# Transposes of x, q, k and output rows by DMA instead of TensorE in a fused attention and feed-forward kernel

## What was changed

x rows, k heads, q heads (the first time, before the shift) and output rows are transposed by DMA from SBUF to SBUF, issued in order from SyncE's queue. The second transpose of q, with the shift, stays on TensorE. `qT` and `kT` are laid out by sequence, and their image part is padded from 36 to 48 columns. Consumers wait for a landing where they waited for a copy. In VectorE's order q's subtraction moves ahead of the norm of x, and in SyncE's order the store of a unit comes behind the transposes.

```diff
+IMG_PAD = 48
+RUN = TXT + IMG_PAD
-        qT = [sb(f"qT{i}", [P, NPT, 2 * SEQ], F16) for i in range(2)]
-        kT = [sb(f"kT{i}", [P, NPT, 2 * SEQ], F16) for i in range(2)]
+        qT = [sb(f"qT{i}", [P, 2, NPT, RUN], F16) for i in range(2)]
+        kT = [sb(f"kT{i}", [P, 2, NPT, RUN], F16) for i in range(2)]
...
+            def turn_rows(n, u, src, dst, s_lo, s_free, s_done):
+                sp.wait_ge(s_lo, at(n, 2, 2))
+                sp.sem_inc(s_turn, 1)
+                if later(n, 1):
+                    sp.wait_ge(s_free, at(plus(n, -1), 2, 2))
+                sp.sem_inc(s_turn, 1)
+                sp.dma_start_transpose(dst[:, :, :, :].rearrange("p c t n -> p (c t) n"),
+                                       src[:, :, 0:3 * P].rearrange("p c n -> p (c n)")).then_inc(s_done[u], 16)
+
+            def turn_heads(n, u, src, dst, s_done):
+                if later(n, 2):
+                    sp.wait_ge(s_st, at(plus(n, -2), TILES, TILES))
+                sp.sem_inc(s_turn, 1)
+                sp.dma_start_transpose(dst[u][:, :, :, 0:TXT].rearrange("p b t n -> p (b t) n"),
+                                       src[:, 0:2 * H, :].rearrange("p g k -> p (g k)")).then_inc(s_done[u], 16)
+                for b in range(2):
+                    r = IMG_AT[b]
+                    sp.dma_start_transpose(dst[u][:, b, :, TXT:RUN],
+                                           src[r:r + IMG_PAD, 2 * H:3 * H, :].rearrange("p g k -> p (g k)"))\
+                        .then_inc(s_done[u], 16)
...
             def step(n, u, ko, kb, kf, kp):
+                prev, nx, n2, v = plus(n, -1), plus(n, 1), plus(n, 2), 1 - u
                 if kp:
-                    load_unit(plus(n, 2), u, kp)
+                    load_unit(n2, u, kp)
                 if ko:
-                    store_unit(plus(n, -1), 1 - u, ko)
+                    turn_rows(prev, v, os_, ou, s_olo, s_ype, s_ou)
+                if kf:
+                    sp.wait_ge(s_klo, at(nx, 1, 1))
+                    sp.sem_inc(s_turn, 1)
+                    turn_heads(nx, v, ks, kT, s_kt)
+                    sp.wait_ge(s_qlo, at(nx, 1, 1))
+                    sp.sem_inc(s_turn, 1)
+                    sp.wait_ge(s_mz, at(nx, 1, 1))
+                    sp.sem_inc(s_turn, 1)
+                    turn_heads(nx, v, qs, qT, s_qt)
+                if kp:
+                    turn_rows(n2, u, xs, xt, s_xlo, s_vmm, s_xt)
+                if ko:
+                    store_unit(prev, v, ko)
...
# ScalarE: rows_copy (xt, ou) is gone; VectorE: heads_copy, heads_copy_1 (kT, qT) are gone
-                if ko:
-                    rows_copy(prev, ou, s_oupe, s_ou, 0)
-                    rows_copy(prev, ou, s_oupe, s_ou, 1)
...
-                    rows_copy(n2, xt, s_xtpe, s_xt, 0)
-                    rows_copy(n2, xt, s_xtpe, s_xt, 1)
...
+                if kf:
+                    q_low(nx)
                 if kp:
                     x_norm(n2, u, kp)
-                if kf:
-                    q_low(nx)
-                    heads_copy(nx, kT[v], s_ktpe, s_kt)
-                    heads_copy_1(nx, kT[v], s_ktpe, s_kt)
-                    heads_copy(nx, qT[v], s_qtpe, s_qt)
-                    heads_copy_1(nx, qT[v], s_qtpe, s_qt)
...
# TensorE
-                    pe.wait_ge(s_xt, at(n, 2, 2))
+                    pe.wait_ge(s_xt[u], at_parity(n, 16))
...
-                    pe.wait_ge(s_kt, at(n, 2, 2))
-                    pe.wait_ge(s_qt, at(n, 2, 2))
+                    pe.wait_ge(s_kt[u], at_parity(n, 48))
+                    pe.wait_ge(s_qt[u], at_parity(n, 48))
...
-                pe.wait_ge(s_ou, at(n, 2, 2))
+                pe.wait_ge(s_ou[u], at_parity(n, 16))
...
-                if ko:
-                    ou_transposes(prev, kf)
-                if kf:
-                    k_transposes(nx)
-                if kf:
-                    q_transposes(nx)
-                if kp:
-                    x_transposes(n2)
```

More of the change, by code:

```diff
@@ L197, in build @@
         s_xn, s_resx, s_resb = sem("xn_ready"), sem("resx_ready"), sem("resb_ready")
-        s_xhi, s_xlo, s_xtpe, s_xt = sem("x_hi"), sem("x_lo"), sem("x_transposed"), sem("xT_ready")
+        s_xhi, s_xlo, s_xt = sem("x_hi"), sem("x_lo"), sems("xT_landed")
         s_qkmm, s_qk, s_vmm, s_v = sem("qk_multiplied"), sem("qk_copied"), sem("v_multiplied"), sem("v_copied")
@@ L203, in build @@
         s_qhi, s_khi, s_qlo, s_klo, s_mz = sem("q_hi"), sem("k_hi"), sem("q_lo"), sem("k_lo"), sem("shift_cleared")
-        s_ktpe, s_kt, s_qtpe, s_qt = sem("k_transposed"), sem("kT_ready"), sem("q_transposed"), sem("qT_ready")
+        s_kt, s_qt = sems("kT_landed"), sems("qT_landed")
         s_sc, s_mx = sem("scores_for_max"), sem("max_taken")
@@ L210, in build @@
         s_onpe, s_rden, s_on = sem("o_transposed"), sem("denominators"), sem("o_normed")
-        s_ohi, s_olo, s_oupe, s_ou = sem("o_hi"), sem("o_lo"), sem("ou_transposed"), sem("ou_ready")
+        s_turn = sem("turn_issued")
+        s_ohi, s_olo, s_ou = sem("o_hi"), sem("o_lo"), sems("ou_landed")
         s_ype, s_y = sem("proj_multiplied"), sem("attention_added")
@@ L537, in tok_copy, with x_high @@
                 nc.scalar.activation(hin[u][0:IMG_END, 2, :], G1[0:IMG_END, 0:D], ACT.Copy).then_inc(s_toksb, 1)
-            def x_high(n):
+            def x_high(n, u):
                 act.wait_ge(s_xn, at(n, C, C))
                 if later(n, 1):
-                    act.wait_ge(s_xtpe, at(plus(n, -1), 2, 2))
+                    act.wait_ge(s_xt[1 - u], at_parity(plus(n, -1), 16))
                 nc.scalar.activation(xs[:, :, 0:D], xn[:, :, :], ACT.Copy).then_inc(s_xhi, 1)
[L546 to L554, removed]
             def qk_copy(n, c):
@@ L589, in head_power, with k_high @@
                 nc.scalar.activation(hrstd[:, :], hrstd[:, :], ACT.Exp, scale=-0.5).then_inc(s_hrstd, 1)
-            def k_high(n, k):
+            def k_high(n, u, k):
                 if k == "A":
@@ L597, in k_high @@
                 if later(n, 1):
-                    act.wait_ge(s_ktpe, at(plus(n, -1), 2, 2))
+                    act.wait_ge(s_kt[1 - u], at_parity(plus(n, -1), 48))
                 src = qk[:, 1, :, :].rearrange("p c (h d) -> p (c h) d", h=H).unsqueeze(2)
@@ L611, in q_high, with shifted_copy @@
                                      scale=SCALE).then_inc(s_qhi, 1)
-            def heads_copy(n, dst, s_pe, s_done):
-                act.wait_ge(s_pe, at(n, 2, 2))
-                nc.scalar.activation(dst[:, :, SEQ:2 * SEQ], item(1), ACT.Copy).then_inc(s_done, 1)
+            def shifted_copy(n, u):
+                act.wait_ge(s_qmpe, at(n, 2, 2))
+                nc.scalar.activation(qT[u][:, 1, :, 0:SEQ], item(1), ACT.Copy).then_inc(s_qm, 1)
             def exps(n, tiles):
@@ L639, in o_copy, with o_high @@
                                          ACT.Copy).then_inc(s_ot, 1)
-            def o_high(n):
+            def o_high(n, u):
                 act.wait_ge(s_on, at(n, C, C))
                 if later(n, 1):
-                    act.wait_ge(s_oupe, at(plus(n, -1), 2, 2))
+                    act.wait_ge(s_ou[1 - u], at_parity(plus(n, -1), 16))
                 nc.scalar.activation(os_[:, :, 0:D], on[:, :, :], ACT.Copy).then_inc(s_ohi, 1)
@@ L653, in step @@
                 if ko:
-                    o_high(prev)
+                    o_high(prev, v)
                 if kf:
@@ L665, in step @@
                 if kf in ("L", "S"):
-                    k_high(nx, kf)
+                    k_high(nx, v, kf)
                 if kb:
-                    heads_copy(n, qT[u], s_qmpe, s_qm)
+                    shifted_copy(n, u)
                     exps(n, range(0, 2))
@@ L687, in step @@
                 if kp:
-                    x_high(n2)
+                    x_high(n2, u)
                 if kb:
@@ L933, in q_low, with shifted_copy @@
                                        op1=ALU.subtract).then_inc(s_qlo, 1)
[L935 to L943, removed]
+            def shifted_copy(n, u):
+                dve.wait_ge(s_qmpe, at(n, 2, 1))
+                V.tensor_copy(qT[u][:, 0, :, 0:SEQ], item(0)).then_inc(s_qm, 1)
             def maxes(n, tiles):
@@ L1183, in tok, with qk_product @@
                 last.then_inc(s_tokmm, 1)
[L1185 to L1194, removed]
+            def qk_product(n, u, k, c):
                 if c == 0:
-                    pe.wait_ge(s_xt, at(n, 2, 2))
+                    pe.wait_ge(s_xt[u], at_parity(n, 16))
                     if later(n, 1):
@@ L1215, in v_product @@
                 last.then_inc(s_vmm, 1)
[L1217 to L1232, removed]
-                    pe.wait_ge(s_kt, at(n, 2, 2))
-                transposes_heads(qs, s_qtpe, before)
             def scores(n, u, tiles, bank_of, keys_out, s_free, s_done):
                 lhs, rhs = (kT[u], qT[u]) if keys_out else (qT[u], kT[u])
+                lhs = lhs[:, :, :, :].rearrange("p b t n -> p (b t n)")
                 for t in tiles:
```

(35 more changed lines are left out.)

## The computation

```python
h = concat([patches(x) @ W.T, txt], axis=1)
# first attention: 12 heads of 16
xn = ln(ln(h)) * g + b
q, k, v = split(xn @ W_qkv + b_qkv)
q, k = ln(q) * qg + qb, ln(k) * kg + kb
h = h + softmax(q @ k.T * 16 ** -0.5) @ v @ W_proj + b_proj
# second attention (no head norms), then the feed-forward block
x = ln(h)
x = x + attn_branch(norm(x))
out = h + x + mlp_branch(norm2(x))
```

## Where the time went without the edit

| | |
|---|---|
| time, median of 3 runs | 2588.79 us (2582.9 to 2603.05) |
| span of the profiled execution | 2600.7 us |
| TensorE matmul busy | 2275.3 us (87%) |
| VectorE busy | 1893.5 us (73%) |
| ScalarE busy | 1379.9 us (53%) |
| GpSimd busy | 795.9 us (31%) |
| DMA queue, share of 16 engines | 8.1% |
| granted TensorE clock, 100 to 1100 us | 0.89 of full speed |

### One profiled run, no edit

The page is one execution under the profiler, slowest core; times in us unless marked ns, Lnnn a source line. Parts: engine busy times, 40 slices in busy tenths (PEclk is TensorE's granted clock), DMA queues, the critical chain, the costliest instruction groups (busy, mean ns, idle before and its releaser), DMA issues.

```text
span 2600.7 us, 71026 instructions
## 1 busy us (share of the span) xinstructions
PE 2275.3 (87%) x27392; PEld 1531.4 (59%) x27392; DVE 1893.5 (73%) x4276; ACT 1379.9 (53%) x2530; POOL 795.9 (31%) x791
## 2 busy tenths in 40 slices
PE   5488888888888889899999999999998688988988
PEld 3255555555555555566566656656665466766666
DVE  5767777777777777766676666666675599888887
ACT  0366656666666665655655555555554333444444
POOL 1222222222222222222222222222221355555554
PEclk9889889999898888899998899899998699999999
DMA  1000000000000000000000000000000122111110
GB/s 68 10 18 21 18 18 18 18 18 18 18 18 18 18 18 18 19 20 27 20 18 27 18 19 29 20 18 27 18 18 15 55 69 74 57 40 38 36 39 17
DMA packets 50286, 69.93 MB, mean 27 GB/s; under 512 B 5136, under 2 KB 29200, under 8 KB 50192
## 3 DMA queue, kind: packets, MB, share of 16 engines
q1 hardware_dynamic: 50192, 68.62, 8.1%
HBM read 41.66 MB, written 26.94 MB: 26 GB/s over the span
## 4 chain that ended last, share of the span: by engine, by line
PE 59%; issue 14%; ACT 9%; DVE 9%; POOL 8%; DMA 0%; ACTq 0%; POOLq 0%; DVEq 0%; SPq 0%
PE bank L1257 15%; PE bank L1147 14%; PE bank L1166 7%; PE bank L1295 5%; POOL probs L510 4%; PE bank L1313 4%; PE bank L1169 4%; ACT probs L626 3%; PE bank L1326 3%; PE bank L1145 3%; DVE negmax L950 2%; DVE hvar L894 2%; POOL resb L498 2%; ACT sq L580 1%; POOL rstd L488 1%
## 5 line engine op out<-in xcount | busy, mean ns | idle before, releaser
L950 DVE TENSOR_REDUCE negmax<-bank 128x3 f32<-128x492 f32 (+1 forms) x768 | 480.3, 665 | 281.3 <-PE bank L1257 272.8
L626 ACT ACTIVATE probs<-bank 128x492 f32<-128x492 f32 (+1 forms) x768 | 411.0, 591 | 59.4 <-PE bank L1257 57.1
L1257 PE MATMUL bank<-kT,qT 64*128 64x164 f16 (+3 forms) x3072 | 279.7, 248 | 115.3 <-DVE negmax L950 79.5
L1257 PE MATMUL bank<-qT,kT 64*128 64x164 f16 (+3 forms) x3072 | 305.7, 242 | 63.3 <-ACT probs L626 48.5
L712 ACT ACTIVATE gT<-bank,b_fc 128x384 f32<-128x384 f32 x384 | 200.5, 578 | 240.6 <-PE bank L1440 229.0
L1257 PEld LDWEIGHTS bank<-kT,qT 64*128 64x128 f16 (+3 forms) x3072 | 143.7, 100 | 266.4 <-DVE negmax L950 140.3
L1257 PEld LDWEIGHTS bank<-qT,kT 64*128 64x128 f16 (+3 forms) x3072 | 156.3, 99 | 209.7 <-ACT probs L626 150.2
L510 POOL TENSOR_TENSOR probs<-gT,probs 128x384 f16<-128x384 f32 x192 | 180.0, 937 | 230.3 <-DVE probs L1075 229.7
L1461 PE MATMUL bank<-w_fc,probs 128*128 128x192 f16 (+2 forms) x3456 | 220.1, 223 | 16.3 <-POOL probs L510 16.3
L460 POOL TENSOR_TENSOR os_<-on,os_ 128x192 f16<-128x192 f32 x64 | 35.1, 548 | 649.9 <-ACT os_ L646 649.9
L1461 PEld LDWEIGHTS bank<-w_fc,probs 128*128 128x128 f16 x3456 | 207.8, 98 | 31.1 <-DVE outb L1064 17.4
(11 more groups left out here) (202 smaller groups left out, 4383.5 us busy)
## 6 DMA issues: line engine op xcount, KB each, us to landing
h_scratch<-outb SPq DMA_DIRECT2D x32, 288.0 KB, 2.1
hin<-h_scratch SPq DMA_DIRECT2D x32, 288.0 KB, 2.8
x_scratch<-outb SPq DMA_DIRECT2D x32, 288.0 KB, 2.1
x2in<-x_scratch SPq DMA_DIRECT2D x32, 288.0 KB, 2.9
h1in<-h_scratch SPq DMA_DIRECT2D x32, 288.0 KB, 3.1
hin<-in_txt SPq DMA_DIRECT2D x32, 192.0 KB, 2.5
out<-outb SPq DMA_DIRECT2D x32, 192.0 KB
patches<-in_patches SPq DMA_DIRECT2D x32, 100.0 KB, 2.2
```

Of the source, the lines that this page charges most:

```text
L626: nc.scalar.activation(probs[0:rows, c, heads_of(g), :], SE[t % 2][0:rows, 0:HG * SEQ].rearrange("p (h s) -> p h s", h=HG), ACT.Exp).then_ ...
L950: V.tensor_reduce(out=negmax[0:rows, c, heads_of(g)], in_=SM[t % 2][0:rows, 0:HG * SEQ].rearrange("p (h s) -> p h s", h=HG), op=ALU.max, a ...
L1257: last = mm(bank_of[t % 2][q:q + m, cols], lhs[r:r + BLK, h // 2, o:o + m], rhs[r:r + BLK, h // 2, SEQ * b:SEQ * (b + 1)], start=True, sto ...
```

## Expected

It took the attention stage as bound by a loop of short handovers between TensorE, VectorE and ScalarE. Net losses of 195 us over 32 units and 40 us over the other 32 led to 2820 us, range 2450 to 3350 us.

## Timing with the edit

Run time went up by 8.2%.

The changed kernel takes 2807.77 us (median of 4, 2804.07 to 2810.16), the kernel before on the same chip 2591.65 us; the ratio is 1.0818, 95% interval 1.0751 to 1.0885. The profiled execution has a span of 2804.4 us against 2600.7 us.

What follows compares the result with a forecast made beforehand.

Steps and rivals of the forecast that it cites:

- the loss in the first 32 units: Attention units of the first kind: a net loss of 6 us a unit, 195 us over 32 units.
- that in the other 32: Attention units whose k is ready earlier, without head norm: an estimated net loss of 1 us a unit, 40 us.
- Even at the plain rate, q lands after it is wanted: End of a first-kind step: at 2.5 us for each 288 KB, q lands at 939.6, wanted at 937.8.
- A transposing transfer takes 1.4 times a plain one of its size, one after the other, so x lands at 947, 8 us late: Transfer queue, first-kind step: 1.4 times plain duration, a guess; x lands at 947, wanted at about 939.
- A unit of the first kind loses 6 us net, one of the second kind 1 us: Attention stage: net losses from late transfers, 195 us over 32 first-kind units and 40 us over the other 32.
- The freed TensorE time is worth 1.8 us a unit: End of an attention step: next scores could start near 937.8, not 939.58; 115 us over 64 units.

## Looking back

### Why the forecast came close, and where it was wrong

The forecast was 2820 us, slower; measured were 2807.77 us. Direction and size came out, the size by luck: the loss in the first 32 units was put too high, that in the other 32 too low, and the errors cancelled.

The main cause of the loss is TensorE's granted clock. A unit is one pair of sequences in one attention block. The clock fell from 0.90 to 0.77 of full speed in the units of the first attention (the first kind) and from 0.94 to 0.77 in those of the second (the second kind), two levels (1.2 and 2.4 GHz) in turn. The transposes taken off TensorE had filled times in which it waits for ScalarE and VectorE: during the exponentials of a unit of the second kind it was busy 5.24 of 6.00 us before and 3.80 of 5.80 us after. Without them it pauses, and behind the pauses the products that remain take longer (the last group of value products 1.34 for 0.79 us).

Shown: putting as many transposes of constants, read by nobody, back in the old places turned 2807.77 into 2723.07 us, although all eight transfers a unit stayed; in that kernel's profiled execution (2688.55 us, its fastest) the second kind of unit was back at 27.73 us (27.72 before). Also shown: with k and q heads back on TensorE, unread transposes for the rows, and rows by DMA, moving one subtraction on VectorE took away a pause of 0.7 us on TensorE in nearly every unit of the second kind and turned 2764.42 into 2620.66 us between the medians. Between the fastest executions (2710.95 and 2608.48 us) and between the profiled ones (2763.79 and 2661.87 us) it was 102 us; the clock in a stretch of second-kind units rose from 0.84 to 0.90. The Trainium skill, "TensorE: Matmul & The Clock Gate", section "A second HAM failure mode: psum-queue depth-cycling", describes a kernel in which brief pauses between groups of matmuls make the clock go back and forth between the same two levels; this last comparison, 0.84 with the pause and 0.90 without, agrees.

Point by point:

- *Even at the plain rate, q lands after it is wanted.* Right for the first kind: TensorE stood still for 1.90 us ahead of its first scores until q had landed, though some 1.2 us of this would have gone to ScalarE's copies in any case. A second cause, but only beside the clock: without the image transposes of k and q (half of the eight issues; the image columns are then stale) no scores of the first kind waited for DMA any more, and the kernel still took 2791.51 us; with the unread work as well it took 2669.13 us, and a unit of the first kind 31.07 us. At the low clock TensorE would have been ready hardly before q landed; at the full clock it stands and waits. Whoever mends one of two costs that run side by side sees little of it.
- *A transposing transfer takes 1.4 times a plain one of its size, one after the other, so x lands at 947, 8 us late.* This step failed. The size hardly counts: SyncE needs 1.3 to 1.5 us to issue any of them, 48 x 768 or 128 x 1536 numbers, against 0.35 to 0.40 us for a plain transfer. The issues of k, q and x filled most of 930.07 to 940.56; x landed near 942.5 (939.29 + the median of 3.2), not at 947, and in 350 to 1000 us TensorE waited for x 0.2 us at most. The Trainium skill, "VectorE: DVE Perf Modes", section "The three transpose paths", gives 1309 ns for a 128 x 128 block by DMA. Here a transfer of twelve such blocks was issued in 1.43 us and landed 3.8 us after its issue began, so the measured cost goes by transfer, not by block.
- *A unit of the first kind loses 6 us net, one of the second kind 1 us.* Measured: 2.44 and 3.79 us (78 and 121 us over 32 units each). The first term was too large because of the step above, the second too small because the clock was not in the sum at all.
- *The freed TensorE time is worth 1.8 us a unit.* This step failed too. Of the 1.8 us between the last exponential and the last products before the change, TensorE spent the first 0.6 us on transposes of q; from 936.00 to 937.14 it worked on value products, which remain. And what moved up ran at a lower clock: after the change the last products start 1.3 us behind the last exponential, but the next scores start 3.95 us behind these products, 2.44 us before. With the clock restored the time is filled by unread work, so it is not free either.

Open: why the second kind of unit ran at a clock of 0.87 with unread work and without image transposes, and at 0.98 with the unread work alone, and which single pause of the changed kernel weighs most. A version that issues fewer transposing transfers with the same data was not tried.

### What to carry to other kernels

Before work is taken off TensorE, look at what stands around it: if other engines set the pace there, the work was filling a wait, and the clock can cost more than the work did. Read the granted clock stretch by stretch together with the pauses. Count transposing DMAs by the number of issues on their queue rather than by bytes, and keep them few where data is wanted within some microseconds; when two causes may run side by side, test them one at a time and together.

### What the runs showed of the hardware

- One pause of 0.7 us on TensorE in nearly every one of 32 units was worth 102 us between the fastest executions (2710.95 to 2608.48 us) and between the profiled ones (2763.79 to 2661.87 us): 3.2 us a unit, over four times its length. It went with a granted clock of 0.84 in place of 0.90.
- Unread transposes made a kernel faster by 85 us (2807.77 to 2723.07 us), with TensorE doing the same number of matmuls (27,392) as before the change.
- The issue of a DMA transpose held SyncE's queue 1.3 to 1.5 us (medians: 1.29 us for 128 x 1152 numbers, 1.43 for 128 x 1536, 1.51 for 48 x 768), so it did not go by the amount of data.
